# Transformer layer in float32: weighted values ahead of the linear piece in each half slot

**Profiler page.** The page is one execution under the profiler, slowest core; times in us unless marked ns, Lnnn a source line. Parts: engine busy times, 40 slices in busy tenths (PEclk is TensorE's granted clock), DMA queues, the critical chain, the costliest instruction groups (busy, mean ns, idle before and its releaser), DMA issues.

```text
span 2055.0 us, 78156 instructions
## 1 busy us (share of the span) xinstructions
PE 2018.2 (98%) x31646; PEld 1145.9 (56%) x31646; DVE 1855.4 (90%) x5383; ACT 1522.5 (74%) x2532; POOL 1367.8 (67%) x1153
## 2 busy tenths in 40 slices
PE   6899999999999999999999999999999999999998
PEld 3455555555555555555555555555555555555554
DVE  6899999999999999999999999999999999999983
ACT  1377777878777778777787777787777787777664
POOL 2657667777667776767677676767766777766632
PEclk8999999999999999999999999999999999999999
DMA  4334343443444443444444344444434344344321
GB/s 135 114 102 123 109 131 105 129 130 106 114 132 109 119 131 106 120 123 110 128 126 113 113 118 128 110 127 118 117 109 127 109 128 130 105 118 119 108 72 36
DMA packets 177745, 236.60 MB, mean 115 GB/s; under 512 B 30376, under 2 KB 115720, under 8 KB 177384
## 3 DMA queue, kind: packets, MB, share of 16 engines
q1 hardware_dynamic: 164464, 226.40, 39.0%
q10 hardware_dynamic: 12920, 5.21, 1.0%
HBM read 53.54 MB, written 18.84 MB: 35 GB/s over the span
## 4 chain that ended last, share of the span: by engine, by line
PE 92%; DVE 1%; issue 1%; ACT 1%; POOL 0%; ACTq 0%; DVEq 0%; POOLq 0%
PE ps_s L487 31%; PE ps_o L510 22%; PE ps_misc L460 18%; PE ps_misc L447 13%; PE ps_misc L434 3%; PE ps_t L497 3%; PE ps_misc L520 2%; DVE junk L753 1%; ACT pt L1030 0%; PE ps_t L651 0%; PE ps_t L690 0%; PE ps_s L561 0%; DVE ps_t L763 0%; DVE x L779 0%; ACT x_res L940 0%
## 5 line engine op out<-in xcount | busy, mean ns | idle before, releaser
L753 DVE CUSTOM_DVE_ANT_1 junk<-ps_s,alibi 128x512 bf16<-128x512 f32 x1972 | 1284.0, 688 | 135.8 <-PE ps_s L487 113.9
L1030 ACT ACTIVATE pt<-ps_t 128x1024 f32<-128x1024 f32 x1024 | 1048.9, 1025 | 385.9 <-DVE ps_t L763 377.5
L497 PE MATMUL ps_t<-at 64*128 64x512 f32 x2048 | 763.2, 452 | 4.6 <-ACT pt L1030 4.3
L487 PE MATMUL ps_s<-at 64*128 64x512 f32 x2004 | 760.2, 456 | 3.3 <-DVE row_max L753 2.4
L510 PE MATMUL ps_o<-pt,v_one 128*17 128x128 f32 x16384 | 638.0, 273 | 0.2
L510 PEld LDWEIGHTS ps_o<-pt,v_one 128*17 128x17 f32 x16384 | 442.1, 98 | 195.1 <-issue 46.0
L763 DVE SCALAR_TENSOR_TENSOR ps_t<-behind,slope,ps_t 128x256 f32<-128x256 f32 x1024 | 492.5, 481 | 17.8 <-PE ps_t L497 17.8
L487 PEld LDWEIGHTS ps_s<-at 64*128 64x128 f32 x2004 | 333.9, 184 | 248.6 <-issue 110.4
L497 PEld LDWEIGHTS ps_t<-at 64*128 64x128 f32 x2048 | 338.6, 184 | 17.8 <-ACT pt L1030 13.0
L447 PE MATMUL ps_misc<-xt,wqkv_t 128*32 128x256 f32 x4096 | 308.2, 392 | 3.5 <-issue 1.5
L1181 POOL TENSOR_TENSOR rope_b<-raw,rope_sin 128x512 f32<-128x512 f32 x128 | 164.0, 1282 | 163.9 <-ACT raw L1012 163.9
(11 more groups left out here) (122 smaller groups left out, 1713.5 us busy)
## 6 DMA issues: line engine op xcount, KB each, us to landing
at<-halves SPq DMA_DIRECT2D x189, 512.0 KB, 4.1
swapped<-rope_b SPq DMA_DIRECT2D x256, 128.0 KB, 2.5
x_in<-in_L_attn_x_dram SPq DMA_DIRECT2D x32, 512.0 KB, 5.9
num<-o_sb SPq DMA_DIRECT2D x512, 32.0 KB, 2.3
spread<-recip_dram SPq DMA_DIRECT2D x126, 128.0 KB
x_res<-in_L_attn_x_dram SPq DMA_DIRECT2D x31, 512.0 KB, 4.2
out_dram<-y SPq DMA_DIRECT2D x31, 512.0 KB, 3.4
at<-turned SPq DMA_DIRECT2D x60, 64.0 KB
```

Source lines behind the costliest of these rows:

```text
L487: pe.matmul(scores_bank(n, t), operand(n, 0)[:, t * P:(t + 1) * P], operand(n, 1), start=True, stop=True).then_inc(s_done, 1)
L497: pe.matmul(ps_t[:, j, :], operand(n, 1)[:, j * P:(j + 1) * P], operand(n, 0), start=True, stop=True).then_inc(t_done, 1)
L753: dve.tensor_tensor_reduce(unused, scores_bank(n, t), table, 1.0, LOWEST, ALU.add, ALU.max, row_max[:, hb % 2, t, hh:hh + 1]).then_inc(max ...
L1030: act.activation(pt[:, h % 2, 2 * pair:2 * pair + 2, :], ps_t[:, 2 * pair:2 * pair + 2, :], ACT.Exp).then_inc(exp_done, 1)
```

**Old kernel.**

- time, median of 3 (lowest to highest): 2057.49 us (2054.07 to 2059.43)
- profiled execution, its time: 2056.35 us
- its span: 2055.0 us
- mean granted TensorE clock: 0.993 of full
- TensorE products (PE) busy: 2018.2 us, 98%
- TensorE weight loads (PEld) busy: 1145.9 us, 56%
- VectorE (DVE) busy: 1855.4 us, 90%
- ScalarE (ACT) busy: 1522.5 us, 74%
- GpSimd (POOL) busy: 1367.8 us, 67%
- scores for the maxima, L487 (PE): 760.2 us, 3.3 us idle ahead of it
- scores for the exponentials, L497 (PE): 763.2 us, 4.6 us idle ahead of it
- weighted values, L510 (PE): 638.0 us, 0.2 us idle ahead of it
- q and k, L447 (PE): 308.2 us, 3.5 us idle ahead of it
- row maxima, L753 (DVE): 1284.0 us, 113.9 us waiting for the scores of L487
- exponentials, L1030 (ACT): 1048.9 us, 377.5 us waiting for the diagonal bias of L763

**Task.**

```python
x = x + attn(layernorm(x))        # the first residual block
x = x + ffn(layernorm(x))         # the second

# attn
q, k, v = split(x @ qkv_w.T)      # q and k are then rotated (rope)
s = einsum('bhqd,bhkd->bhqk', q, k) * SCALE + alibi
out = einsum('bhqk,bhkd->bhqd', softmax(s), v) @ proj_w.T + proj_b

# ffn
x @ W.T + b + (x @ V_r) @ C.T
```

**Change tried.** The two calls of `weighted_values` in a half move from behind all the linear work, the transpositions and `max_rows` to directly behind the scores. No other engine's program is changed.

```diff
                                 if slot == NH + 1 and t == 0:
                                     pe.wait_ge(max_done, T * NH)
                                 unread_scores(nt, t)
+                    if nv is not None:
+                        weighted_values(nv, 2 * half)
+                        weighted_values(nv, 2 * half + 1)
                     for u in range(2):
                         b, quarters = due(now, *V[u])
                         for quarter in quarters:
@@ -635,9 +638,6 @@
                             turn_tokens("x2t", b, kc, x_hat2, xhat_done2, b + 1, x2t_done)
                     if hb is not None and half == 1:
                         max_rows(hb)
-                    if nv is not None:
-                        weighted_values(nv, 2 * half)
-                        weighted_values(nv, 2 * half + 1)
 
             last_batch_products(keep_busy)
```

**Predicted.** TensorE, busy 98% of the span, was taken as the bound, with a tie on itself; stalls from later readers, 0.8 us per batch or about 25 us for 32 batches, led to 2082 us, between 2056 and 2112.

**Outcome.** The kernel now needs 2.3% more time.

The changed kernel takes 2103.52 us (median of 4 runs, 2101.62 to 2105.27), the kernel before 2057.07 us beside it (2054.07 to 2059.43). The ratio is 1.0232, with a 95% interval from 1.022 to 1.0244: about 46 us slower. The span of the profiled execution went from 2055.0 to 2100.3 us, at a granted clock of 0.995 against 0.993, so the clock has no part in it.

The account below looks back on a forecast made before the run.

Parts of the forecast that it names:

- On TensorE itself a tie: On TensorE, linear piece and weighted values trading places: 0.44 + 1.00 = 1.44 us, as 0.89 + 0.55 before.
- The addition waits 0.3 to 0.4 us; 0.1 to 0.4 us of stall, in four halves of a batch: VectorE's addition waits for the linear piece ending about 0.44 us later, delaying the next exponential; about 0.2 us were spare.
- 0.8 us per batch, about 25 us: Sum of the stalls behind additions, ScalarE's copies and VectorE's lag; the 25 us are for 32 batches.
- ScalarE's copies behind two-quarter pieces, 0.15 us in two or three halves: Copies by ScalarE behind two-quarter linear pieces add perhaps 0.15 us in two or three halves.
- A little more: Lag on VectorE adds a little to the loss per batch; no separate size given.
- The way to the other side: Copies and additions spill little, linear work stops waiting for its bank: 0.02 us per half, 2037 us; faster by over 0.3%: 0.12.

**Why the prediction was right in its mechanism, and where it was off.**

**The kernel got slower because the linear piece ends about 0.44 us later in each half, and the engines that read it then come too late for TensorE's own next products; once per batch the weighted values, which now come sooner, also find their own bank not yet copied out.** The number that shows it: with VectorE's diagonal bias put ahead of its addition from the linear bank, and ScalarE's copy of the weighted values ahead of its copy out of that bank, TensorE's new order unchanged, the time fell from 2103.5 to 2044.0 us, 11 us below the kernel before (2055.3 beside it). The first edit alone took off 43 us, the second alone 15.

The measured time lies inside the stated range of 2056 to 2112 us but 21 us above the forecast of 2082. The delay behind the additions was foreseen; the stall for the copy was not, and moving that copy gave 15 us. That the range held in spite of it is owed to its width and not to the sum.

**"On TensorE itself a tie": nearly right.** The forecast was 0.44 + 1.00 us for weighted values and a two-quarter linear piece in the new order, as against 0.89 + 0.55 in the old. Measured: 0.448 + 0.977, so 1.425 against 1.437, and with one quarter 0.993 against 1.006 us. The switch to products of 64 rows costs about 0.1 us behind either kind of product: 0.550 against 0.448 us for the weighted values, 0.977 against 0.887 for two quarters of linear work. The Trainium skill, "TensorEngine Tiling (Array Packing)", section "Key Properties", says that a change of tiling mode drains the engine; the traces agree in so far as a switch costs time: 0.98 us for a linear piece ahead of the scores and 0.89 ahead of weighted values that use all 128 rows as it does. The gain of 0.013 us in each half with linear products (26 of 32) was set at nothing. It is 0.33 us per batch; with both readers moved a batch took 0.34 us less than before, 11 us in all, of which a wait of 0.055 us that the kernel before had is a part.

**"The addition waits 0.3 to 0.4 us; 0.1 to 0.4 us of stall, in four halves of a batch": right in the stall, and the wait was a little longer.** At the feed-forward piece of the forecast the addition waited 0.51 us. The halves two behind the four additions grew by 0.30, 0.23, 0.23 and 0.23 us, 1.0 us per batch or 26 us over the 26 batches measured. VectorE takes its instructions in order: the addition waits, and the diagonal bias behind it, the last of whose scores had started 2.49 us before it, waits too; then comes the exponential, then the product into its banks. The Trainium skill, "TensorE: Matmul & The Clock Gate", section "Architectural detail: the array is 16× 32×32, not 1× 128×128", calls the queues of VectorE and ScalarE strictly first in, first out; the traces agree, since changing the order in the program, and nothing else, took 43 us off.

**"0.8 us per batch, about 25 us": undersized; it was 1.61 us per batch over batches 3 to 28, and 46 us in the whole run.** The terms: the four stalls came to 1.00 us, within their range. "ScalarE's copies behind two-quarter pieces, 0.15 us in two or three halves" were not seen: the two halves behind each piece of v and behind the two-quarter piece of q and k are within 0.06 us of before, and the largest of these differences, 0.05 us, went with the diagonal bias moved ahead of the addition. "A little more" for lag on VectorE was 0.20 us in one half and 0.06 in another, mostly given back in three halves that became 0.21 us shorter. The remaining 0.55 us is the next term.

**The term that was missing: the copy of `ps_o`, the bank of the weighted values.** The forecast said that the semaphores of the weighted values have been reached before they start. That holds for the exponentials. It fails for the one that says that the bank `ps_o` has been copied, which the first weighted values of each group of four heads wait for. They moved ahead by the length of the linear piece, 0.89 us, while ScalarE's copy stands behind its copy of the transposed tokens, itself waiting 0.35 us for the late piece. Once per batch this made a half 0.55 us longer (2.106 to 2.659 us); with the copy moved ahead of ScalarE's work on the linear bank that half took 2.088 us, and the kernel 15 us less.

**The way to the other side, 2037 us through linear work that no longer waits for its bank (0.02 us per half).** That gain is not there: from the first scores of a half to what follows them TensorE took 0.693 us in the kernel before and the same 0.693 us with the new order and both readers moved. What the new order gives, 2044.0 us at best, comes mainly from the switches above.

**What the controls add.** The order on VectorE is not good or bad by itself: with the diagonal bias ahead of the addition the kernel before became 22 us slower (2076.9 us), because its next linear piece, directly behind the scores, then waited 0.24 us for the bank in four halves of a batch. With the weighted values ahead of the linear piece only in the four halves that end an addition's piece, the kernel took 2092.6 us, 37 us over the kernel before: partly by late exponentials, partly by the same wait for the bank, since an early piece then follows a late one. With the new order in all but these four halves and the one with the copy it took 2058.1 us, level with before, with two halves of a batch 0.15 and 0.09 us longer by new waits where an early piece follows a late one. So the price does not go by the number of switched halves.

**What to carry to other kernels.**

When two pieces of work change places on the busiest engine and its own sum stays the same, write down for each piece who reads its result, what stands behind that reader in the reader's queue, and how much time is spare until the busiest engine needs it; do the same for each bank that the earlier piece now wants sooner. A new order on one engine may need a new order on its readers: here the swap alone cost 46 us, VectorE's new order alone cost 22 us, and the swap with both readers reordered gained 11. Idle time by group hides such stalls where products on different rows overlap; compare the starts, half by half.

**What the runs showed that was not expected.**

- A wait of 0.24 us of one 64-row product does not show as idle time: at 1022.04 us of the changed kernel the product for the exponentials starts 0.24 us after the first scores for the maxima (1021.80), while the page puts only 5.6 us of TensorE's idle time down to exponentials in the whole run. The starts give about 1 us per batch.
- TensorE's busy time rose by 28.5 us, from 2018.2 to 2046.7, for the same 31,646 instructions at nearly the same clock (0.993 and 0.995). It is no measure of work here.
